# Attention and a gated feed-forward layer on eight cores: order of the weight products, of the transposes in one stage, of the operand loads and of the key blocks changed

## The edit

- W makes M first (passes 0 and 1) and G after it. The last pass of G goes bank by bank, and between its banks stand the transposes of A's first unit and the row vectors. GpSimd forms two of the three weighted row sums. One buffer `wtmp` is left of two.
- A puts the transposes of the next unit before the groups 0, 2, 4 and 5 of the eight matmul groups (before: after the groups 1, 3, 5 and 7). `ytmp` is double, each block of x has a semaphore of its own, and the store of y moves from ScalarE's queue to SyncE's, ahead of the loads of x.
- U, B and D get their first operands one stage ahead, into other places in SBUF. `uops` holds 4 slots, not 8.
- In B each group of queries begins with the two key units that the group before ended with, and does not load them again; the order of the query blocks in the last two visits of a group is mixed.

```diff
     def w_sync(e):
+        for n in range(4):
+            piece(n)
...
+        for n in range(4, 32):
+            e.wait_ge(s_whi, n - 3)
+            e.wait_ge(s_wlo, n - 3)
+            if n % 2 == 1:
+                e.wait_ge(s_wpm, (n - 3) // 2)
+            piece(n)
+        for b in range(4):
+            e.dma_start(out=xin[0][b].ap(), in_=xr3[b]).then_inc(s_xld[0][b], 16)
...
     def w_tensor(e):
+        for jj in range(8):
+            if jj % 2 == 0:
+                e.wait_ge(s_wea, jj // 2 + 1)
+            else:
+                e.wait_ge(s_wed, jj // 2 + 1)
+            for k in range(8):
+                t = w_block(e, 3, k, jj)
+            t.then_inc(s_wp, 1)
+            if jj >= 3 and jj < 7:
+                a_transposes(e, 0, jj - 3)
+            if jj == 4:
+                w_bias(e)
+            if jj == 5:
+                w_rows(e, 0, acc_hl[1])
+            if jj == 6:
+                w_rows(e, 1, acc_hl[0])
...
+    def w_gpsimd(e):
+        for k in range(16):
+            n = 2 * k + 1
...
+            e.wait_ge(s_wld[n % 4], 16 * (n // 4 + 1))
+            t = acc if k == 0 else w_prod.ap()
+            e.drain()
+            e.tensor_scalar(t, wstg[n % 4].ap(), c_vec.ap()[:, col:col + 1], None,
+                            op0=OP.mult).then_inc(s_wpm, 1)
+            if k > 0:
+                e.drain()
+                e.tensor_tensor(acc, acc, t, op=OP.add).then_inc(s_wpa, 1)
...
     def a_sync(e):
         for u in range(NU):
+            e.wait_ge(s_yl, 4 * (u + 1))
+            e.dma_start(out=yops.ap()[u].rearrange("s p h c n -> p s (h c n)"),
+                        in_=yt[u % 2].ap().rearrange("p (s m) -> p s m", s=8)
+                        ).then_inc(s_yst[u % 2], 16)
             if u + 2 < NU:
                 e.wait_ge(s_cq, u + 1)
                 for b in range(4):
+                    e.dma_start(out=xin[u % 2][b].ap(), in_=xr3[(u + 2) * 4 + b]
+                                ).then_inc(s_xld[u % 2][b], 16)
...
+            if u == NU - 2:
+                u_loads_early(e)
...
     def a_tensor(e):
         for u in range(NU):
             y = yt[u % 2]
-            e.wait_ge(s_yh, 4 * (u + 1))
-            e.wait_ge(s_yl, 4 * (u + 1))
-            for j in range(4):
-                for low in range(2):
...
-                if u + 1 < NU:
-                    a_transposes(e, u + 1, j)
+            turns = (2, 3, 5, 6) if u == 0 else (0, 2, 4, 5)
+            for g in range(8):
+                if u + 1 < NU and g in turns:
+                    a_transposes(e, u + 1, turns.index(g))
+                if g == 0:
+                    e.wait_ge(s_yh, 4 * (u + 1))
+                    e.wait_ge(s_yl, 4 * (u + 1))
...
     def u_sync(e):
+            if u == 1:
...
+                b_load_t(e, 0, 0)
+                b_load_t(e, 0, 1)
+            if u == NU - 1:
+                e.wait_ge(s_up, 14 * (NU - 1))
...
+                b_load_y(e, 0)
+                b_load_u(e, 0)
...
+    for g in range(NG):
+        old = list(range(2 * g - 2, 2 * g)) if g else []
+        for ku in old + [k for k in range(2 * g + 2) if k not in old]:
+            visits.append((g, ku))
+            fresh.append(ku not in old)
...
+        order = range(8) if whole else (4, 0, 5, 1, 6, 2, 7, 3) if ku == 2 * g else (7, 4, 6, 5)
...
+    def d_loads_early(e):
+        e.wait_ge(s_ct, 4 * NU)
+        d_load(e, 0)
+        for k in range(3):
+            d_weight(e, 2, k)
...
+        d_load(e, 1)
+        for k in (3, 4):
+            d_weight(e, 2, k)
```

More of the change, by code:

```diff
@@ L106, in build_core @@
[L106 to L116, removed]
@@ new lines, in build_core @@
+    wstg = [at(f"wstg{i}", 80 + 4 * i, 1024, F32) for i in range(4)]
+    w_accq = at("w_accq", 96, 1024, F32)
+    w_acck = at("w_acck", 100, 1024, F32)
+    w_row = w_accq
+    w_prod = at("w_prod", 104, 1024, F32)
+    ring = [at(f"ring{i}", 108 + 8 * i, 4096, BF16) for i in range(8)]
+    wtmp = at("wtmp", 172, 4096, F32)
+    wout = at("wout", 188, 7168, BF16)
+    acc_hl = [at("acc_hl0", 88, 2048, BF16), at("acc_hl1", 92, 2048, BF16)]
+    bnst = at("bnst", 202, 48, F32)
+    mv = at("mv", 202, 8, F32, 192)
@@ L135, in w_sync @@
         e.dma_start(out=c_eps, in_=epsd.ap()).then_inc(s_const, 16)
[L136 to L143, removed]
+        e.dma_start(out=bo_row.ap(), in_=bobd.ap()).then_inc(s_bo, 16)
@@ new lines, in w_block @@
+    def w_block(e, p, k, jj):
+        pair, row, half = jj // 4, jj // 2 % 2, jj % 2
+        blk = 2 * (p % 2) + pair + 4 * row
+        a, b = ring[k].ap()[:, 0:2048], ring[k].ap()[:, 2048:4096]
+        out = ps[WBANK[jj]].ap()
+        ah = a[:, blk * 128:(blk + 1) * 128]
+        al = a[:, 1024 + blk * 128:1024 + (blk + 1) * 128]
+        bh = b[:, half * 512:(half + 1) * 512]
+        bl = b[:, 1024 + half * 512:1024 + (half + 1) * 512]
+        e.matmul(out, ah, bh, start=k == 0, stop=False)
+        e.matmul(out, ah, bl, start=False, stop=False)
+        return e.matmul(out, al, bh, start=False, stop=k == 7)
@@ L145, in w_tensor @@
     def w_tensor(e):
-        for p in range(4):
+        for p in range(3):
             for k in range(8):
-                if p % 2 == 0:
+                if p != 1:
                     e.wait_ge(s_whi, 8 * p + 2 * k + 2)
                     e.wait_ge(s_wlo, 8 * p + 2 * k + 2)
-                a, b = ring[k].ap()[:, 0:2048], ring[k].ap()[:, 2048:4096]
                 for jj in range(8):
[L153 to L169, removed]
@@ L173, in w_tensor @@
                         t.then_inc(s_wk, 1)
[L175 to L184, removed]
@@ new lines, in w_bias @@
+    def w_bias(e):
+        e.wait_ge(s_ones, 1)
+        e.wait_ge(s_alo, 2)
+        e.wait_ge(s_wea, 6)
+        e.wait_ge(s_wed, 6)
+        out = ps[4].ap()
+        for c in range(8):
+            for h in range(2):
+                e.matmul(out[:, c:c + 1],
+                         acc_hl[0].ap()[:, 1024 * h + c * 128:1024 * h + (c + 1) * 128],
+                         ones_b.ap()[:, 0:1], start=h == 0, stop=h == 1,
+                         skip_group_check=True)
+        e.matmul(out[:, 8:9], ones_b.ap(), cst_hl.ap()[:, 0:1], start=True, stop=False,
+                 skip_group_check=True)
+        e.matmul(out[:, 8:9], ones_b.ap(), cst_hl.ap()[:, 1:2], start=False, stop=True,
+                 skip_group_check=True).then_inc(s_rows, 1)
@@ new lines, in w_rows @@
+    def w_rows(e, v, hl):
+        e.wait_ge(s_alo, 2 + v)
+        e.wait_ge(s_row, 1 + 2 * v)
+        for half in range(2):
+            out = ps[4 + half].ap()
+            if v == 1 and half == 1:
+                e.wait_ge(s_row, 3)
+            e.matmul(out, ones_b.ap(), hl.ap()[:, half * 512:(half + 1) * 512],
+                     start=True, stop=False)
+            e.matmul(out, ones_b.ap(), hl.ap()[:, 1024 + half * 512:1024 + (half + 1) * 512],
+                     start=False, stop=True).then_inc(s_rows, 1)
@@ L273, in w_vector @@
-        e.wait_ge(s_wp, 32)
-        e.wait_ge(s_bo, 16)
-        e.memset(ones_b.ap(), 1.0)
+        m_low(0)
+        for n in range(16, 30):
+            piece(n)
+        m_low(1)
+        piece(30)
+        piece(31)
         e.tensor_tensor(cst_p.ap(), c_vec.ap()[:, 0:8], c_vec.ap()[:, 8:16], op=OP.mult)
@@ new lines, in w_vector @@
+        a_stats(e, 0)
+        acc_low(e, 0, w_acck, acc_hl[0])
+        acc_low(e, 1, w_accq, acc_hl[1])
+        a_stats2(e, 0)
+        w_copies_v(e, 0)
+        w_combine(e)
+        w_low(e, 0)
+        a_stats(e, 1)
+        a_stats2(e, 1)
+        w_copies_v(e, 1)
+        w_combine(e)
+        w_low(e, 1)
+        w_copies_v(e, 2)
+        a_ycombine(e, 0, 0)
+        a_ylow(e, 0, 0)
+        a_ycombine(e, 0, 1)
+        e.wait_ge(s_rows, 1)
+        e.tensor_scalar(c_tb.ap(), ps[4].ap()[:, 0:8], 1.0 / 32, None, op0=OP.mult)
@@ new lines, in w_vector, with w_row_out @@
+        e.tensor_scalar(c_cst, ps[4].ap()[:, 8:9], 1.0 / 32, None,
+                        op0=OP.mult).then_inc(s_row, 1)
+        a_ylow(e, 0, 1)
+        acc_low(e, 2, bo_row, acc_hl[0])
+        w_combine(e)
+        a_ycombine(e, 0, 2)
+        w_row_out(e, w_row, 0, 1.0 / 32)
+        a_ylow(e, 0, 2)
+        a_ycombine(e, 0, 3)
+        w_row_out(e, bo_row, 1, 1.0)
+        a_ylow(e, 0, 3)
+        w_copies_v(e, 3)
+        w_combine(e)
+    def w_row_out(e, row, v, scale):
+        for half in range(2):
+            e.wait_ge(s_rows, 2 + 2 * v + half)
+            e.tensor_scalar(row.ap()[:, half * 512:(half + 1) * 512], ps[4 + half].ap(), scale,
+                            None, op0=OP.mult).then_inc(s_row, 1)
@@ L341, in job, with m_high @@
-        def job(j):
-            p, pair = j // 2, j % 2
-            tmp = wtmp[j % 2].ap()
-            if j >= 2:
-                e.wait_ge(s_wjl, j - 1)
-                e.wait_ge(s_wjp, j - 1)
-            for row, slot in ((0, 0), (1, 1)):
-                jj = 4 * pair + 2 * row
-                e.wait_ge(s_wp, 8 * p + jj + 1)
```

(224 more changed lines are left out.)

862 lines of the change are left out of this document (360 added, 502 removed).

## The computation

```python
def attn(x, Wq, bq, Wk, bk, Wv, bv, Wo, bo):
    q = x @ Wq.T + bq; k = x @ Wk.T + bk; v = x @ Wv.T + bv
    scores = q @ k.T / sqrt(1024)
    masked = where(causal, abs(scores), -inf)      # scores * sign(scores)
    return (softmax(masked) @ v) @ Wo.T + bo

def ffn(x, W_r, W_k, W_v, mu_r, mu_k):
    x_prev = shift_down_by_one_row(x)
    xr = mu_r * x + (1 - mu_r) * x_prev
    xk = mu_k * x + (1 - mu_k) * x_prev
    return sigmoid(xr @ W_r.T) * (relu(xk @ W_k.T) ** 2 @ W_v.T)

x = x + attn(layernorm(x), ...)
x = x + ffn(layernorm(x), ...)
```

## Where the time went without the edit

| what | value |
| --- | --- |
| time, median of 3 runs | 3677.75 us (3672.2 to 3679.38) |
| profiled execution, slowest core | span 3682.0 us (cores 3656.6 to 3682.0) |
| TensorE busy | 3266.5 us, 89%, mean granted clock 0.942 |
| VectorE / ScalarE / GpSimd busy | 43% / 30% / 11% |
| start of W, 0 to 100 us | TensorE busy 77.62, clock 0.92 |
| rest of W's matmuls, 100 to 230 us | TensorE busy 102.19, clock 0.88 |
| W's row vectors and change to A, 230 to 270 us | TensorE busy 11.04, clock 0.59 |
| U, 796 to 1095 us | TensorE busy 292.49 for 1344 matmuls, clock 0.99 |
| change from U to B, 1095 to 1164 us | TensorE busy 25.91, clock 0.63 |
| B, 1164 to 2630 us | TensorE busy 1420.16, clock 0.99 |
| change from B to C, 2630 to 2690 us | TensorE busy 13.82, clock 0.50 |
| C, 2690 to 3058 us | TensorE busy 357.08, clock 1.00 |
| D, 3097 to 3682 us | TensorE busy 569.93, clock 0.98 |

### Profiler output for the unedited kernel

The page is one execution under the profiler, slowest core; times in us unless marked ns, Lnnn a source line. Parts: engine busy times, 40 slices in busy tenths (PEclk is TensorE's granted clock), DMA queues, the critical chain, the costliest instruction groups (busy, mean ns, idle before and its releaser), DMA issues.

```text
span 3682.0 us, 42877 instructions; the slowest of 8 cores (3656.6 to 3682.0 us)
## 1 busy us (share of the span) xinstructions
PE 3266.5 (89%) x15750; PEld 1560.1 (42%) x15750; DVE 1568.7 (43%) x2402; ACT 1089.6 (30%) x1682; POOL 405.0 (11%) x208
## 2 busy tenths in 40 slices
PE   7756878769986899999999999999589997999998
PEld 3323434324433445444444444445244443444443
DVE  5534545413332324423345233334455544666664
ACT  3223444312221112221222212222256642333332
POOL 1100000004442101110122101111100000000000
PEclk9878989889997999999999999999789998999999
DMA  5504444356657522521226212212453325333331
GB/s 146 163 6 127 136 141 134 132 177 194 205 183 241 192 72 93 191 103 58 78 101 204 100 58 78 78 66 92 137 205 135 136 88 181 115 115 115 120 113 64
DMA packets 145325, 466.94 MB, mean 127 GB/s; under 512 B 11488, under 2 KB 11744, under 8 KB 139872
## 3 DMA queue, kind: packets, MB, share of 16 engines
q1 hardware_dynamic: 114384, 353.56, 28.8%
q0 software_dynamic: 18624, 69.21, 4.8%
q10 hardware_dynamic: 12112, 41.42, 3.7%
HBM read 286.94 MB, written 177.21 MB: 126 GB/s over the span
## 4 chain that ended last, share of the span: by engine, by line
PE 77%; DMA 6%; DVE 6%; ACT 5%; issue 2%; DVEq 2%; SPq 1%; ACTq 1%; POOL 1%; POOLq 0%
PE ps L439 8%; PE ps L441 8%; PE ps L442 8%; PE ps L1007 6%; PE ps L1039 6%; PE ps L1041 6%; PE ps L1008 6%; PE ps L1040 6%; PE ps L1009 6%; DMA tk<-tops 2%; PE ps L1332 2%; PE ps L1333 2%; PE ps L1334 2%; PE ps L538 2%; PE ps L539 2%; PE ps L540 2%
## 5 line engine op out<-in xcount | busy, mean ns | idle before, releaser
L1007 PE MATMUL ps<-yk,tk 128*128 128x512 bf16 (+2 forms) x1216 | 428.5, 357 | 69.3 <-DMA yk<-yops 40.6
L1008 PE MATMUL ps<-yk,tk 128*128 128x512 bf16 (+2 forms) x1216 | 428.1, 357 | 0.0
L1009 PE MATMUL ps<-yk,tk 128*128 128x512 bf16 (+2 forms) x1216 | 427.2, 356 | 0.0
L1039 PE MATMUL ps<-uk,b_ph 128*128 128x512 bf16 x1056 | 401.0, 380 | 0.0
L1041 PE MATMUL ps<-uk,b_pl 128*128 128x512 bf16 x1056 | 400.9, 380 | 0.0
L1040 PE MATMUL ps<-uk,b_ph 128*128 128x512 bf16 x1056 | 400.8, 380 | 0.0
L1137 ACT ACTIVATE b_a<-ps,c_q 128x512 f32<-128x512 f32 (+3 forms) x144 | 93.7, 651 | 1028.5 <-PE ps L1009 1028.5
L538 PE MATMUL ps<-yt,mrow 128*128 128x512 bf16 x512 | 201.3, 393 | 100.1 <-DVE yt L594 100.1
L1075 DVE TENSOR_SCALAR_CACHE_REDUCE b_js<-b_a,b_nm 128x512 f32<-128x512 f32 (+2 forms) x112 | 78.0, 696 | 422.2 <-ACT b_a L1137 419.4
L1108 DVE SCALAR_TENSOR_TENSOR b_o<-b_o,b_al,ps 128x512 f32<-128x512 f32 x224 | 165.7, 746 | 205.3 <-PE ps L1041 204.8
L831 POOL TENSOR_TENSOR uout<-utmp,uout 128x4096 bf16<-128x4096 f32 x16 | 127.2, 7953 | 821.5 <-ACT uout L814 821.5
(11 more groups left out here) (183 smaller groups left out, 5414.4 us busy)
## 6 DMA issues: line engine op xcount, KB each, us to landing
yk<-yops SPq DMA_DIRECT2D x80, 512.0 KB, 6.0
uk<-uops SPq DMA_DIRECT2D x80, 512.0 KB, 6.5
yops<-yt ACTq DMA_DIRECT2D x8, 4096.0 KB, 18.4
uops<-uout SPq DMA_DIRECT2D x16, 2048.0 KB, 9.5
yl<-yops SPq DMA_DIRECT2D x56, 512.0 KB, 15.1
xin<-x SPq DMA_DIRECT2D x32, 512.0 KB, 13.6
tops<-tout SPq DMA_DIRECT2D x32, 512.0 KB, 2.6
tk<-tops SPq DMA_DIRECT2D x16, 1024.0 KB, 16.3
```

Of the source, the lines that this page charges most:

```text
L1007: e.matmul(out, th, yh, start=cc == 0, stop=False, skip_group_check=True)
L1008: e.matmul(out, th, yl_, start=False, stop=False, skip_group_check=True)
L1009: t = e.matmul(out, tl, yh, start=False, stop=cc == 7, skip_group_check=True)
L1039: e.matmul(out, ph[:, ks], uh, start=kc == 0, stop=False)
```

## Timing with the edit

| | before | changed |
| --- | --- | --- |
| time, median of 4 runs | 3678.57 us | 3478.01 us (3466.92 to 3497.24) |
| profiled execution, slowest core | 3682.0 us | 3478.9 us (cores 3437.1 to 3478.9) |
| TensorE busy | 3266.5 us, 89% | 3262.4 us, 94% |
| mean granted clock, slowest core | 0.942 | 0.962 |

What follows compares the result with a forecast made beforehand. The prediction took TensorE to bound the kernel, with the gain in its idle time and slow matmuls after it; 95 + 55 + 32 + 38 + 30 + 25 = 275 us off 3678 gave 3403 us, range 3355 to 3460.

Steps and rivals of the forecast that it cites:

- stage A: In A, the wait of 100.1 us for the low half of y mostly goes and the clock rises: 95 us in all.
- a few us per unit: In A, the y store queued ahead of the x loads may delay a norm and hold ScalarE this long.
- 415 us of idle time: TensorE's idle time of about 415 us stands in W, in A and at the changes of stage.
- A rise from 0.88 in A: In stage A, TensorE's granted clock of 0.88 should rise; counted within the 95 us for A.
- The weight stage and the way into A: W and its end: idle time up to 270 us and a few more behind shrinks, start and loads stay: 55 us.
- A to U: At the change from A to U, the 34.1 us wait for y goes, less a little: 32 us.
- U to B: At the change from U to B, the 40.6 us wait goes, a short pipeline filling stays: 38 us.
- Inside B: In B, the 28.7 us for T go and small blocks are mixed with large ones: 30 us.
- C to D: From C to D, a stretch of 39 us with 18.27 busy at clock 0.72 gives 25 us.
- The change from B to C: Between B and C, 46 us idle stays, as the first norms still wait for the last block.
- The forecast way to a slower kernel: A's units wait for y store and x loads, 256 us; GpSimd's sums hold weight loads, 64 us: 3723 us; slower 0.03.

## Looking back

### Why the prediction was right in its direction and wrong in its size

Forecast was a kernel 275 us faster, at 3403 us (3355 to 3460); it is 200 us faster, at 3478 us. That the changes of stage and the weight stage would give most of their idle time back held. The step that failed is stage A, which was to give 95 us and gave 13: the store of y ahead of the loads of x was put at "a few us per unit", and it kept a unit of A as long as before. The other terms were off by +24 us (the weight stage) and -14 us (the rest), which in part hid it. The forecast also put all of TensorE's 415 us of idle time into W, A and the changes of stage; by the windows of the kernel before it is 337 us there and 78 inside U, B, C and D. No term of the sum rests on it.

**The main cause of the gain** is idle time of TensorE at the starts and ends of stages, with an unchanged number of matmuls: TensorE is busy for 3262.4 us where it was 3266.5, and the span lost 203.1 us. The start with the weight stage gave 78.6 us, the change to U 34.2, the rest of U with the change to B 27.6, B 25.2, C 2.1 and D with its start 22.2. With only the early loads of U's and B's operands undone the kernel took 3519 us, 41 us more (26 us when each is taken by its ratio to the kernel before, timed beside it), and waited again 33.2 and 34.4 us for them. That D's early loads gave the 22.2 us, and the order of the key blocks the 25.2, is read from the waits; neither was undone alone.

**Stage A: forecast 95 us, measured 13.2.** The forecast had two halves. That the three matmul groups behind the last transposes would cover the chain of copy, sums and splits was right: that wait fell from 100.1 to 9.4 us (12.2 and 4.6 of them lie ahead of A's first matmul and count with the weight stage here, so some 8 us of the 95 were booked there). But it put the cost of the store of y ahead of the loads of x at a few us per unit. In the trace x landed 19.6 us after its issue (13.6 before), while the transposes at their new places need it earlier, and TensorE waited 50.7 us in six units, up to 12.4 us each. A unit stayed at 61.7 us (61.3 to 61.5 before). With the four loads issued ahead of the 4 MB store, and nothing else edited, x landed in 9.6 us, a unit took 46.2 us and the kernel 3412 to 3414 us: of the 75 us by which the gain fell short, 65 are this one order in a queue. Issuing x ahead of the last store of T as well gave 3409 us, hardly better. With the transposes at their old places and the queue as changed the kernel took 3494 us, with the old places and early x 3487 us: the new places are worth 16 us at most with late x (near the spread of the runs), and 78 us with x in time.

**The clock.** A rise from 0.88 in A was forecast. From A's first matmul to its last it was 0.90 before and 0.86 in the changed kernel, 0.78 to 0.81 for three units on the slowest core, and TensorE was busy 22 us longer there for the same work. This took back 22 of the 35 us of idle time that A lost. The clock is not what holds a unit at 60 us, as three cores at 0.87 to 0.94 needed 60 us too and waited instead (58 to 64 us in all, the slowest core 50.7); but it made the slowest cores later: they began A's last product at 669 to 671 us, the four others at 642 to 659. With x in time the clock in a unit was 1.00, and all eight cores began that product at 598 to 601 us. So the late x cost idle time on some cores and clock on others, and both went with it.

**The weight stage and the way into A: forecast 55 us, measured 78.6.** The forecast went by idle time up to 270 us and "a few more" and left out that A's first matmul came only at 295 us, and that TensorE also ran at 0.92, 0.88 and 0.59 there. W's last matmuls now begin at 211.0 us (225.3 before), and from there to A's first it is 5.4 us (69.7 before). The overlap of A's first transposes with the last pass of W, which looks like the heart of it, was worth 10 us at A's start and nothing that can be measured at the end: with it undone the kernel took 3484 to 3491 us, at a ratio that is the changed kernel's within the noise. So most of this gain, the largest of all, comes from the order of the products, from GpSimd's share of the row sums or from the first norm, which is now made during W; none of these was tried alone, and which gives how much stays open.

**A to U: forecast 32, measured 34.2 at the start of U,** but 12.7 us of that were given back in U's first block, where ScalarE waited for a store of T that stood in the queue behind the last store of y and the early loads. **U to B: forecast 38, measured 27.6 together with that loss;** B's first scores came 0.6 us after U's last product (41.4 before), as hoped, and then 10.6 us went to the wait for the mask, which is loaded only when U is over (8.9 us before). **Inside B: forecast 30, measured 25.2** with that wait in it; the waits for T fell from 28.7 to 8.0 us. **C to D: forecast 25, measured 24.3** (2.1 in C, 22.2 from D's start on). The change from B to C was forecast to stay, and it did: its longest wait is 28.3 us, 25.5 before.

The forecast way to a slower kernel was this same queue at full price, 256 us, and GpSimd holding the weight loads. The queue's true price was 65 us (74 by the ratios): the stores and loads of a unit fit into its 60 us, and only x's lateness by some 10 us per unit counts. GpSimd's sums held the queue of the loads for some 26 us in ten waits, not 64, and W got shorter all the same.

The Trainium skill, page "DMA: Bandwidth & Descriptors", section "Queues, rings and completion order", says that each DMA engine takes the descriptors of one queue in the order of its ring and serves different queues in turn. The traces agree: a load of x landed in 9.6 us ahead of the store, in 13.6 us beside it in another queue (the kernel before, where ScalarE issued the store), and in 19.6 us behind it in the same queue.

### What to carry to other kernels

When a kernel waits for the end of a chain and a change takes that wait away, look for the operand that is next to come late: its transfer was hidden before and is needed sooner now. A large store that nobody waits for belongs behind the small loads that somebody waits for; here the order of two statements cost 65 us, most of the 78 us that the rearrangement of the transposes is worth with x in time. (Another queue may help as well: x landed in 13.6 us there in the kernel before. It was not tried with the new places.) Loads made one stage ahead need the same look: they delay the last stores of the stage they run in, and the one small load that is left at the old place (here a mask, 10.6 us) is what the next stage then waits for.

### What the runs showed of the hardware

- The granted clock took a value between its two levels for a long time: 0.81 of 2.4 GHz on core 0 of the changed kernel from 404 to 439 us, with a matmul of 512 columns every 0.26 us, where at 1.00 it is every 0.22. Cores 0, 1, 6 and 7 had 0.76 to 0.78 in the two windows of 60 us from 370 to 490 us, cores 2 to 5 had 0.87 to 0.91 in the same windows, with waits of the same kind (core 3: 49.8 us in all, core 4: 63.5, core 0: 50.7); what makes the difference between the cores, no run here shows. The Trainium skill, page "TensorE: Matmul & The Clock Gate", section "What's actually happening", states that the share of clock pulses let through takes one of two values only, for 1.2 and 2.4 GHz; this stretch differs, and the measurement decides.
- A slower clock costs less than it seems where a transfer sets the pace: of two cores in the same 60 us, the one at 0.89 did 224 matmuls and transposes and the one at 0.78 did 215, 4% fewer at a clock 12% lower, since both waited for the same kind of transfer. Over the whole stage the first was 15 us ahead. With the transfer in time all eight cores ended within 12 us of each other (3399.0 to 3411.0), where they had been 42 us apart (3437.1 to 3478.9).
